# Shared expert interleaved with the next batch's graph attention, and the last stage in another order

## The edit

In the first layer, stage a now loads the shared expert's two halves first. After the attention of batch 0, each batch b from 1 to 3 runs interleaved with the shared expert over the four tiles of batch b - 1, half a tile (`half`) between steps of the threshold search; the last four tiles run alone. The attention works in two PSUM banks instead of eight (`ABANKS`), there are four sigmoid tiles instead of two, the shared expert's rows lie in the weight region of an expert that is loaded later (`NEAR`), and the routed experts' weights come three chunks to a tile. The gate weights are transposed at the start, and the moments of a batch are taken as soon as it is mixed.

In stage d the pass that masked exponent bits is dropped: the scaled copy is `Abs` into bf16 instead of `Copy` into f32. The first two transposes of the hidden tile move ahead of the next tile's last gate chunk, VectorE's and ScalarE's orders change to match, the last tile accumulates in a bank of its own, and the last batch is stored by tiles.

```diff
@@ a_sync
-            for e in range(5):
-                load_slot(sp, e, expert_src(e))
             for h in range(2):
-                load_slot(sp, 5 + h, shared_src(h))
+                load_slot(sp, h, shared_src(h))
+            for t in range(TT):
+                for n, e, j in early_chunks(t):
+                    load_chunk(sp, n, j, expert_src(e))
+                sp.wait_ge(SH.x_ok, t + 1)
+                sp.dma_start(xn_dram[t * P:(t + 1) * P, :], near(t).xn[:, t % 2, :]).then_inc(xn_st[t % 2], 16)
...
@@ a_tensor
+            for b in range(1, B + 1):
+                t0 = (b - 1) * R
+                if b > 1:
+                    turn_hidden(2 * t0 - 1)
+                pe.wait_ge(x1_ok, b * R)
+                if b < B:
+                    project(b)
+                if b > 1:
+                    finish(2 * t0 - 1)
+                if b < B:
+                    similarities(b)
+                turn_rows(t0)
+                if b == 1:
+                    pe.wait_ge(split_l, 2 * NCH)
+                for i in range(2 * R):
+                    t, h, u = t0 + i // 2, i % 2, 2 * t0 + i
+                    if i > 0:
+                        turn_hidden(u - 1)
+                    pe.wait_ge(SH.tx_lo, t + 1)
+                    pe_hg(SH, near(t), t % 2, E - 2 + h, 0 if b < B else h)
+                    if h == 0:
+                        logits(t)
+                        if t + 1 < t0 + R:
+                            turn_rows(t + 1)
+                    if b < B and i == 5:
+                        count_missed(b)
+                    if b < B and i == 6:
+                        turn(b, (0, 1))
+                    if b < B and i == 7:
+                        turn(b, (2, 3))
+                    if i > 0:
+                        finish(u - 1)
...
@@ a_vector
+            def half(u, t0, pair):
+
+                t, h = u // 2, u % 2
+                if u > 2 * t0:
+                    low(u - 1)
+                dve_hid(dve, SH, near(t), h, u, pair)
+                if h == 0:
+                    dve.wait_ge(lg_mm, t + 1)
+                    v.tensor_scalar(LG[:, t, :], bank[7][:, 0:E], 1.0 / W_SCALE, None, ALU.mult).then_inc(lg_sb, 1)
+                    if t + 1 < t0 + R:
+                        dve_lo(dve, SH, near(t), (t + 1) % 2, t + 1)
+                    if t + 2 < t0 + R:
+                        norm(t + 2)
+                    if t > t0:
+                        y_in(t - 1)
+
+            def enter(t0):
+
+                if t0:
+                    low(2 * t0 - 1)
+                dve.wait_ge(x1_ok, t0 + R)
+                row_moments(link, t0 // R, bnst)
+                rsqrt(link, MV[:, t0:t0 + R, 1], RSTD[:, t0:t0 + R], R)
+                norm(t0)
+                norm(t0 + 1)
+                if t0:
+                    y_in(t0 - 1)
...
+            for b in range(1, B):
+                t0 = (b - 1) * R
+                u = 2 * t0
+                enter(t0)
+                search_start(b)
+                dve_lo(dve, SH, NEAR, t0 % 2, t0)
+                search_step(0)
+                half(u, t0, 0)
+                search_step(1)
+                half(u + 1, t0, 0)
+                search_step(2)
+                half(u + 2, t0, 0)
+                window((0, 1))
+                half(u + 3, t0, 0)
+                window((2,))
+                half(u + 4, t0, 0)
+                window((3,))
+                pick_threshold()
+                half(u + 5, t0, 0)
+                check_threshold(b)
+                adjacency(b)
+                half(u + 6, t0, 0)
+                mix(b, (0, 1))
+                half(u + 7, t0, 0)
+                mix(b, (2, 3))
...
@@ stage d
-            link(v.tensor_scalar(e.bitcast(I32), e.bitcast(I32), 0x7F800000, 0x00400000, ALU.bitwise_and, ALU.bitwise_or))
...
-            nc.scalar.activation(e, x, ACT.Copy, scale=2.0 ** 20).then_inc(s.up_ok, 1)
+            nc.scalar.activation(e, x, ACT.Abs, scale=2.0 ** 20).then_inc(s.up_ok, 1)
...
                 for c in range(FCH):
+                    if c == FCH - 1 and not first:
+                        t_h(n - 1, 1 - p, 0)
+                        t_h(n - 1, 1 - p, 1)
...
             gates(TT - 1, 1, False)
-            second(TT - 2, 0, lambda: None)
-            second(TT - 1, 1, lambda: None, True)
+            second(TT - 2, 0)
+            t_h(TT - 1, 1, 0, True)
+            down(TT - 2, FCH - 1, bank[6])
+            t_h(TT - 1, 1, 1, True)
+            for c in range(FCH):
+                down(TT - 1, c, bank[0])
+                if c < 2:
+                    t_h(TT - 1, 1, c + 2, True)
...
-            for b in range(B):
+            for b in range(B - 1):
                 sp.wait_ge(x4_ok, (b + 1) * R + 1)
                 sp.dma_start(out_rows[:, b * R:(b + 1) * R, :], X[:, b * R:(b + 1) * R, :]).then_inc(out_done, 16)
-            sp.wait_ge(out_done, 16 * B)
+            for t in range(TT - R, TT):
+                sp.wait_ge(x4_ok, t + 2)
+                sp.dma_start(out_rows[:, t:t + 1, :], X[:, t:t + 1, :]).then_inc(out_done, 16)
+            sp.wait_ge(out_done, 16 * (B - 1 + R))
```

More of the change, by code:

```diff
@@ L217, in chunk_dst, with load_chunk, split_hi @@
             return W2[0:rows_of(m, k0, nk), bass.ds(slot * W2N + lo * (W2N // 2) + k0 * D, D)]
+        def load_chunk(sp, n, j, src):
+            last = j - NBUF if j >= NBUF else max(i for i in range(NCH) if i % NBUF == j) - NCH
+            if n > 0 or last >= 0:
+                sp.wait_ge(split_l, n * NCH + last + 1)
+            sp.dma_start(chunk_stage(j), chunk_src(j, src)).then_inc(stage_in[j % NBUF], 16)
         def load_slot(sp, n, src):
             for j in range(NCH):
[L222 to L226, removed]
+                load_chunk(sp, n, j, src)
+        def split_hi(act, n, slot, chunks):
+            for j in chunks:
                 act.wait_ge(stage_in[j % NBUF], n * (16 * PER_BUF[j % NBUF]) + 16 * (j // NBUF + 1))
@@ L254, in shared_src, with early_chunks @@
             return sw1[:, h * I:(h + 1) * I], sw3[:, h * I:(h + 1) * I], sw2[h * I:(h + 1) * I, :]
+        EXPERTS_IN = [(2 + e, e, j) for e in range(LATE) for j in range(NCH)]
+        def early_chunks(t):
+            return EXPERTS_IN[3 * t:3 * t + 3]
         def a_sync(sp):
@@ L276, in a_gpsimd @@
             b_constants(pool, link)
-            for e in range(5):
-                split_lo(pool, e, e)
             for h in range(2):
-                split_lo(pool, 5 + h, E - 2 + h)
+                split_lo(pool, h, E - 2 + h)
+            for e in range(LATE):
+                split_lo(pool, 2 + e, e)
+            pool.wait_ge(split_l, 7 * NCH)
+            pool.wait_ge(SH.y_mm, TT - R)
+            pads(link, [LATE])
         def a_scalar(act):
@@ L292, in a_scalar, with head, sigmoids, mixes @@
             nc.scalar.activation(wqkT.rearrange("p a b -> p (a b)"), bank[4][:, 0:2 * P], ACT.Copy).then_inc(ctxT_sb, 1)
-            def head(b, first):
-                for i, (dst, src) in enumerate(((qT, bank[2]), (kT, bank[3]))):
+            def head(b):
+                for i, dst in enumerate((qT, kT)):
                     act.wait_ge(qk_mm, b * 2 + (i + 1))
-                    nc.scalar.activation(dst, src[:, :], ACT.Copy).then_inc(qk_sb, 1)
+                    nc.scalar.activation(dst, ABANKS[i], ACT.Copy).then_inc(qk_sb, 1)
                 for r in range(R):
                     act.wait_ge(sim_mm, b * R + (r + 1))
[L299 to L303, removed]
+                    nc.scalar.activation(sim[:, r, :], ABANKS[r % 2], ACT.Copy).then_inc(sim_sb, 1)
+            def sigmoids(b, rows):
+                act.wait_ge(sim_sb, b * R + R)
+                for r in rows:
+                    nc.scalar.activation(sig[r], sim[:, r, :], ACT.Sigmoid, scale=SIM_SCALE).then_inc(sig_sb, 1)
+            def mixes(b, rows):
+                for r in rows:
                     xt = X[:, b * R + r, :]
@@ L306, in head @@
                                          bias=BE[:, bass.ds(b * R + r, 1)]).then_inc(xmix, 1)
[L308 to L327, removed]
+            head(0)
+            act.wait_ge(gw_mm, 1)
+            nc.scalar.activation(gwT[:, 0, :], bank[7][:, 0:KD * E], ACT.Copy, scale=W_SCALE).then_inc(gw_hi, 1)
+            sigmoids(0, range(R))
+            act.wait_ge(coef_ok, 1)
+            mixes(0, range(R))
@@ new lines, in a_scalar @@
+            for h in range(2):
+                split_hi(act, h, E - 2 + h, range(NCH))
+            for b in range(1, B):
+                t0 = (b - 1) * R
+                if b > 1:
+                    act_thi(act, SH, NEAR, 1, 2 * t0 - 1)
+                head(b)
+                act_hi(act, SH, NEAR, t0 % 2, t0)
+                for i in range(2 * R):
+                    t, h, u = t0 + i // 2, i % 2, 2 * t0 + i
+                    if i > 0:
+                        act_thi(act, SH, NEAR, 1 - h, u - 1)
+                    act_sil(act, SH, NEAR, h, u, 0)
+                    if h == 0 and t + 1 < t0 + R:
```

(209 more changed lines are left out.)

319 lines of the change are left out of this document (144 added, 175 removed).

## The computation

```python
# layer 0: graph attention; adj_raw is layernorm(x)
sim = einsum('bhnd,bhmd->bnm', Q, K) / (sqrt(d) * H)
threshold = top_k(sim, int(n * 0.3))[0][:, :, -1:]
A = sigmoid(sim) * (sim >= threshold)
A = (A + swapaxes(A, -1, -2)) * 0.5
x = x + tanh(g_xattn[0]) * ((1 - gamma) * layernorm(x) + gamma * A)
# layer 0: experts on layernorm(x); 2 of 8 routed by x @ gate_w.T, and one shared expert
shared = silu(x @ sw1) * (x @ sw3) @ sw2
x = x + tanh(g_ffn[0]) * (y + shared)
...
# layer 1, at its end: every operand rounded to fp8 in blocks of 32
h = silu(mx_linear(x, gate_w)) * mx_linear(x, up_w)
x = x + tanh(g_ffn[1]) * mx_linear(h, down_w)
```

## Baseline

| | |
|---|---|
| median of 3 runs | 1956.93 us (1955.55 to 1957.12) |
| profiled execution, its own time | 1957.01 us |
| its span | 1955.3 us, mean granted clock 0.894 |
| TensorE matmul busy | 1497.8 us (77%) |
| VectorE busy | 1418.6 us (73%) |
| ScalarE busy | 725.9 us (37%) |
| GpSimd busy | 455.1 us (23%) |

### Its profile

One profiled execution on the slowest core, in us unless ns is written; L12 is line 12 of the kernel. 1 busy time (PEld: TensorE's weight loads), 2 busy tenths in 40 slices (PEclk: granted clock), 3 DMA queues, 4 the chain that ended last, 5 costly groups with the idle time before them and its releaser, 6 DMA issues.

```text
span 1955.3 us, 24379 instructions
## 1 busy us (share of the span) xinstructions
PE 1497.8 (77%) x8186; PEld 723.0 (37%) x8186; DVE 1418.6 (73%) x2514; ACT 725.9 (37%) x1048; POOL 455.1 (23%) x438
## 2 busy tenths in 40 slices
PE   1211229999288888816898888989799999999997
PEld 1100116666155555501222222222244444444443
DVE  6688675333689998689887878886586777768675
ACT  2235431212244444412665656657222222122221
POOL 2033230000066666451000000000132222223222
PEclk7555559999599999956999999999899999999999
DMA  3022120001445555363320020212500000000000
GB/s 132 9 80 89 51 71 23 22 22 56 127 130 162 169 161 178 119 171 76 65 45 11 15 41 0 46 26 44 108 1 1 21 0 0 21 0 0 22 0 22
DMA packets 114987, 114.33 MB, mean 58 GB/s; under 512 B 59400, under 2 KB 87304, under 8 KB 114896
## 3 DMA queue, kind: packets, MB, share of 16 engines
q1 hardware_dynamic: 109136, 94.29, 17.4%
q0 software_dynamic: 5760, 18.88, 3.6%
HBM read 59.53 MB, written 31.46 MB: 47 GB/s over the span
## 4 chain that ended last, share of the span: by engine, by line
DVE 37%; PE 32%; issue 16%; POOL 6%; DMA 5%; ACT 3%; SPq 1%; DVEq 0%; POOLq 0%; ACTq 0%
PE PS L580 7%; PE PS L1299 6%; DVE WORK L1424 5%; PE PS L1278 5%; PE PS L595 4%; PE PS L1287 3%; POOL BIG L1623 3%; DVE BIG L1618 2%; DVE WORK L407 2%; DVE WORK L1684 2%; DVE BIG L1617 2%; DVE BIG L1619 2%; DVE WORK L1666 2%; ACT BIG L1631 1%; DMA WORK<-in_L_ffn_down_w_dram 1%
## 5 line engine op out<-in xcount | busy, mean ns | idle before, releaser
L1424 DVE TENSOR_REDUCE WORK<-PS 128x1 f32<-128x512 f32 x512 | 326.4, 686 | 71.7 <-PE PS L1278 68.7
L1817 PE MATMUL PS<-BIG 128*128 128x512 f16 x1536 | 338.1, 382 | 9.1 <-DVE BIG L1888 6.7
L1206 ACT ACTIVATE BIG<-PS 128x1024 f32<-128x1024 f32 x256 | 261.4, 1024 | 166.2 <-PE PS L1287 165.3
L580 PE MATMUL PS<-BIG,WORK 128*128 (+1 forms) x1728 | 274.3, 316 | 4.8 <-DVE WORK L615 2.4
L1278 PE MATMUL PS<-BIG 128*128 128x512 f16 x512 | 205.3, 404 | 69.8 <-DVE WORK L1424 52.4
L1817 PEld LDWEIGHTS PS<-BIG 128*128 128x128 f16 x1536 | 150.6, 98 | 194.0 <-issue 12.2
L580 PEld LDWEIGHTS PS<-BIG,WORK 128*128 128x128 f16 x1728 | 169.7, 99 | 91.8 <-issue 4.0
L1840 PE MATMUL PS<-BIG 128*128 128x512 f16 x768 | 175.2, 382 | 16.3 <-DVE BIG L1912 16.3
L595 PE MATMUL PS<-BIG,WORK 128*128 (+1 forms) x648 | 152.0, 380 | 34.0 <-DVE WORK L624 32.7
L1287 PE MATMUL PS<-BIG 128*128 128x512 f16 x512 | 155.4, 387 | 0.1
L1299 PE MATMUL PS<-BIG 128*32 128x512 f32 x1024 | 138.8, 614 | 9.9 <-issue 6.9
(11 more groups left out here) (225 smaller groups left out, 2263.8 us busy)
## 6 DMA issues: line engine op xcount, KB each, us to landing
wdq_scratch<-WORK SPq DMA_DIRECT2D x48, 256.0 KB, 3.5
WORK<-in_L_ffn_w_dram SPq DMA_DIRECT2D x32, 352.0 KB, 3.5
y_scratch<-WORK SPq DMA_DIRECT2D x40, 256.0 KB, 2.9
BIG<-BIG SPq DMA_DIRECT2D x96, 64.0 KB, 2.3
X<-in_x_dram SPq DMA_DIRECT2D x4, 1024.0 KB, 10.1
WORK<-in_L_ffn_w_dram SPq DMA_DIRECT2D x16, 256.0 KB, 2.8
xn_scratch<-WORK SPq DMA_DIRECT2D x16, 256.0 KB, 2.0
WORK<-in_L_ffn_gate_w_dram SPq DMA_DIRECT2D x16, 256.0 KB, 4.2
```

The costliest lines, as they stand in the source:

```text
L580: ins = nc.tensor.matmul(bank[1 + 2 * m + up][:, 0:I], xT[:, p, a, k * P:(k + 1) * P], W13[:, bass.ds(slot * W13N + (w * half + k * 2 * I ...
L1206: nc.scalar.activation(PB[:, tp, 2 * h:2 * h + 2, :], BPAIR[h % 2], ACT.Exp, scale=SOFT_SCALE).then_inc(exp_ok, 1)
L1424: v.tensor_reduce(MXU[:, g % 2, c:c + 1], ABANK[i], AX_X, ALU.max, negate=True).then_inc(max_ok, 1)
L1817: ins = nc.tensor.matmul(bank[b], fxT[:, p, a, k * P:(k + 1) * P], w[:, c, l, k, :], start=(i == 0), stop=(i == 3 * KD - 1))
```

## Expected

Attention was taken as bound by VectorE, the shared expert and last stage by TensorE, mixed phases as paced by VectorE; 1957 - 74 (interleave) - 12 (last stage) = 1871 us, range 1842 to 1908.

## Timing with the edit

Change in run time: -4.8%.

| | before | changed |
|---|---|---|
| median | 1956.24 us (4 runs) | 1861.64 us (4 runs, 1859.98 to 1867.28) |
| ratio | | 0.9524, 95% interval 0.9501 to 0.9547 |
| profiled execution, span | 1955.3 us | 1865.5 us |
| shared expert ends | 493.2 us | 429.3 us |
| first gate matmul of the last stage | 1384.49 us | 1316.00 us |

The two profiled spans differ by 89.8 us. By the stage marks, 63.9 us lie in the first stages (493.2 - 429.3), 4.6 between them and the last stage, 21.3 in the last stage. The profiled execution of the changed kernel was the longest of its four.

The account below looks back on a forecast made before the run.

Parts of the forecast that it names:

- 74 us from running the shared expert beside the attention: First stages: attention bound by VectorE, shared expert by TensorE; interleaved they end at 419 us against 493.2, gaining 74 us.
- 12 us from the last stage: Last stage: 6 us over 14 tiles, 5 us at the end, 1 us from the earlier start.
- the sum: First stages' end: 77.4 + 3 x 92 + 11 + 52 + 3 for the change of buffers = 419 us.
- 66 us for the last four tiles with what stands around them: End of the first stages: the sum's closing terms, 11 + 52 + 3 us, the 3 for the change of buffers.
- The first batch: Start of the first stages: the first batch's attention stays alone, entered in the sum at 77.4 us.
- A mixed phase: A batch's attention beside four tiles, paced by VectorE: 84 us, taken as 92 with waits between engines.
- The bare sum of VectorE's stream: Mixed phase: 53.5 us of attention, 22.8 for four tiles, about 8 of moments and norms: 84 us.
- The slow clock as the way to a loss: Mixed phases: gaps hold TensorE at the lower clock, a phase takes 145 us, ending at 2018 us; slower had chance 0.05.
- 6 in the loop over the tiles: Last stage's loop: reordering and dropped VectorE pass give at most 0.8 us a tile, taken as 6 us over 14 tiles.
- 5 at the end: Last stage's end, 13.5 us without TensorE: overlapped transposes, second accumulator and single-tile stores may return 5 us.
- 1 at its start: Start of the last stage: the earlier start returns 1 us.

## Review

### Why the total came out as forecast, and which terms did not

The forecast was 1871 us: 74 us from running the shared expert beside the attention, with VectorE as the pacing engine, and 12 us from the last stage. Measured were 1861.6 us against 1956.2 us, 94.6 us. The main cause is the interleave: with it alone, and the last stage as before, the kernel took 1891.4 us, a gain of 65.2 us. The new order and rounding of the last stage gave the other 29.8 us. Both are gains as argued, but the first was forecast 9 us too large and the second 18 us too small, less than half of what it is; that the misses partly cancelled is luck.

**The interleave, mechanism: right.** Before, attention left TensorE mostly idle (busy in 13.6 us of a batch's 64.8) and the shared expert left VectorE mostly idle (busy in 5.7 us of a tile's 12.75). Beside each other they take 90 to 99 us for a batch and four tiles, where one after the other they took 116 us (64.8 + 4 x 12.75). That VectorE paces the phases was tested: with the counting passes of the threshold search done twice, 29.3 us more of VectorE work in the three phases, TensorE's unchanged, made them 18.0 us longer. The other 11 us went into waits that VectorE had anyway.

**The interleave, size: the sum put its end at 419 us, it was 429.3 us.** Two terms were too small; the last one, 66 us for the last four tiles with what stands around them, came out at 63.9.
- The first batch was taken over at 77.4 us and took 83.9 us. Before, GpSimd was idle beside the first search; now it splits the shared expert's weights there (18.9 us busy in 55.3 us), and VectorE's busy time for the batch rose from 41.8 to 50.4 us. Six of the search's operations on 128 x 4 that had taken 0.16 to 0.17 us took 0.45 to 0.88 us on average; with two smaller rises these make up 8.5 us, the whole of it. Each one of over 1 us lay under a GpSimd split. This is read from the traces and was not isolated by a run. The Trainium skill, "SBUF — State Buffer", section "Who interferes with whom", says that a VectorE instruction with two SBUF inputs contends with a GpSimd instruction that reads SBUF, that one in a two-port mode contends with GpSimd too, and that the form of `tensor_scalar` which also writes out its accumulator is not among those that can enter such a mode; the trace agrees: the counting passes kept 746 ns, the two-input pass behind them went from 692 to 836 ns.
- A mixed phase was put at 92 us and took 89.7, 99.1 and 92.7 us. The second and third hold waits of 14.1 and 8.5 us for a store of normed rows that stood in the DMA queue behind weight loads waiting for their buffers. With the store issued first these phases took 85.5 and 85.3 us and the kernel 1843.05 us. The bare sum of VectorE's stream in the forecast, 84 us before its allowance for waits, matches that length by luck: VectorE is busy in 65 us of the 85, where the sum's terms hold 80 of work. About 7 us too much came from batches in which GpSimd's splits had stretched the short operations (VectorE busy 49.1 us, against 41.8 in the batch without splits). Another 7 came from the tile that was read as typical: 1.7 of its 5.7 us were roots for twelve row tiles, done once in the stage and counted four times (one group of them below). And about 18 us of the 85 are waits, over half of them for the SiLU of a gate product (29.8 us over three phases).

```profile
L163 DVE TENSOR_SCALAR NEWT<-NEWT 128x12 f32<-128x12 f32 x3 | 0.5, 173 | 0.1
```

**The slow clock as the way to a loss: did not come.** The forecast's strongest way to a slower kernel was that gaps hold TensorE at the lower clock and a mixed phase takes 145 us. The granted clock in the mixed phases was 0.83 to 0.85, nearer the upper level, although the attention alone had run at 0.53; TensorE was busy in 65 to 70 us of a phase, against 58 at full clock in the forecast. A phase of 145 us was never near. (By the forecast's own terms, with 145 us instead of 92 in each of three phases, the kernel would end at 1871 + 3 x 53 = 2030 us, not at the 2018 us that it gave.)

**The last stage: the step that failed is the 12 us** (6 in the loop over the tiles, 5 at the end, 1 at its start). The loop had 0.8 us of idle TensorE in each tile and was given half of it back in the forecast; the trace shows all of it gone, 34.2 to 33.3 us a tile, about 12.6 us over 14 tiles (0.9 x 14). From the first gates of the stage to the last tile's, its first tile included, it is 11.7 us (510.9 to 499.2). The order did that: with the masking pass put back into the changed kernel a tile still took 33.3 us, and with the pass dropped alone it still took 34.2 us. Before, the first transposes of the hidden tile stood behind the last gate chunk, and `down` waited 0.8 us for their copy and subtraction; now a gate chunk runs in between. The end got 9.6 us shorter, not 5 (59.9 to 50.3 us from the last tile's first gates). TensorE's waits there fell from 7.4 us to 1.8 us. The twelve matmuls behind the longest of them took 4.26 us at a granted clock of 0.64, after 4.80 us without work; the twelve behind the longest wait of the changed kernel take 2.76 us at 1.00, after 1.79 us. From the last matmul to the end of the kernel it took 5.5 us, now 3.2. These three make 9.4 of the 9.6 us. The hand-over into the stage gave 4.6 us by the spans, not 1 (4.0 against the kernel with the interleave alone): TensorE's wait before the first gates fell from 5.24 to 2.37 us, and what ends it now is a weight load. The other 1 to 2 us lie ahead of that wait and have no cause on record.

**The dropped pass** took one VectorE instruction out of every rounding and was worth little: 3.4 us alone, and inside the changed kernel 8.0 us by the medians or 3.5 us by the profiled executions. The loop's length did not change with it in either kernel, since TensorE paces it.

The pieces of the last stage, 11.7, 9.6 and 4.6 us, make about 26 us, as do the profiled spans with the stage as before and as changed (1891.7 - 1865.5); the medians differ by 29.8 us, the changed kernel's profiled execution having been its longest.

Left open: which edit gave which part of the 9.6 us of the end, as the second accumulator, the overlapped transposes and the single-tile stores were not run alone.

### What to carry to other kernels

Two stages bound by different engines are worth interleaving; size the joined phase by the pacing engine's own stream, and look for what that engine will now wait on, above all a store that shares an in-order queue with loads blocked on buffers. Put the transfer that frees a buffer ahead of the loads that wait for one: here that exchange was worth 18.6 us (1861.6 to 1843.05 us). In a loop that one engine fills to 98%, as TensorE did here, only removing that engine's own wait counted; taking a pass off its neighbour changed nothing but the ends of the stage. And before a stretch is multiplied in a sum, see that it holds no work that is done only once.

### What the hardware showed that was not expected

- Where GpSimd's work moved, its cost moved to what VectorE did there: operations of 128 x 4 that take 0.16 to 0.17 us alone came to as much as 1.47 us beside a weight split, and dropping the instruction that stood under a 3.64 us GpSimd product only put the next one under it (3.48 us became 3.75 us). This agrees with the ports shared by the two engines, which the Trainium skill, "SBUF — State Buffer", section "Who interferes with whom", calls an exclusive lock.
- With TensorE busy in pieces for 68 to 79% of a phase, its granted clock stood at 0.83 to 0.88 instead of the 0.53 of the attention alone. The 24 matmuls of a gate and hidden product took 5.4 us at the start of the first mixed phase, behind a wait of 4.6 us, and 3.7 us in the steady last tiles.
- A short wait can cost more than itself: at the end of the last stage twelve matmuls took 4.38 us at a clock of 0.62 behind a wait of 2.27 us, and 2.76 us at 1.00 behind one of 1.79 us. The two waits also stand at different times, so this shows no limit for how long a wait may be.
